# Second normalisation transposed by DMA on SyncE's queue alone, with the second half's loads and stores on GpSimd's

### What does this kernel compute?

```python
def attn(x):                          # x: (2048, 2048) on each core, already layer-normalised
    xn = rmsnorm(x)
    out_gate = silu(xn @ Wga.T) * (xn @ Wgb.T)
    f = sigmoid(xn @ Wf.T + bf)
    z = (xn @ Wz.T) * sigmoid(xn @ Wzg.T)
    h = linear_scan(f, z)             # along the tokens
    return (out_gate * h) @ Wout.T + bout + x

def ffn(h):                           # 32 experts of rank 16, the best two of each token
    sc = h @ Wr.T
    g = softmax(sc) masked to its top 2, divided by its sum
    hU = einsum('bth,shr->btsr', h, U)
    out = einsum('bts,btsr,srh->bth', g, hU, V)
    return out * (0.9 + 0.2 * (g @ sigmoid(attr @ Wa[0])))

x = x + attn(layernorm(x))
x = x + ffn(layernorm(x))             # "second normalisation" is this layernorm
```

### What does the change do?

The 16 TensorE transposes of a chunk, and the two copies from PSUM, become one transposing DMA from `h2` to `h2T`, issued by SyncE when both halves of `h2` are written and the last chunk's H has read `h2T`. H waits for this DMA, and the next N waits for it before it writes `h2`. The stores of the output and the loads of residuals 6 to 15 go from SyncE's queue to GpSimd's. In the order of steps, T stays one projection ahead but H, G and V come one projection later than before, and a chunk follows the one before it after three projections or more in place of two. SyncE walks the steps, and issues the loads of gated blocks 2 and 3 ahead of the first T and at chunk 8's first projection.

```diff
-    last = -2
+    last = -3
     for c in range(NC):
-        at = max(w.index((c, ND - 1)) + 2, last + 2)
+        at = max(w.index((c, ND - 1)) + 2, last + 3)
         last = at
-        steps += [((at - 1, -1), ("N", c, 0)), ((at, 1), ("T", c, 0)), ((at + 1, 2), ("H", c, 0)),
-                  ((at + 4, 3), ("G", c, 0)), ((at + 5, 4), ("V", c, 0))]
+        steps += [((at - 1, -1), ("N", c, 0)), ((at, 1), ("T", c, 0)), ((at + 2, 2), ("H", c, 0)),
+                  ((at + 5, 3), ("G", c, 0)), ((at + 6, 4), ("V", c, 0))]
...
             e.wait_ge(p_w, 16)
             load_gt(2)
-            for c in range(NC):
-                if c == 6:
+            for kind, c, n in STEPS:
+                if kind == "T":
+                    e.wait_ge(a_h2, c + 1)
+                    e.wait_ge(d_h2, c + 1)
+                    if c:
+                        e.wait_ge(p_hu, c)
+                    e.dma_start_transpose(out=h2T.rearrange("p (k t) -> p k t", t=128), in_=h2).then_inc(l_h2T, 16)
+                elif kind == "W" and (c, n) == (8, 0):
                     e.wait_ge(p_w, 32)
                     load_gt(3)
-                i = c % XSLOT
-                e.wait_ge(d_ring, ring_at[("V", c, ND - 1)])
-                e.dma_start(out=out_h[c * 128:(c + 1) * 128, :], in_=X[i]).then_inc(s_out[i], 16)
-                if c + XSLOT < NC:
-                    load_X(c + XSLOT)
...
         @block.gpsimd
...
+            for c in range(NC):
+                i = c % XSLOT
+                e.wait_ge(d_ring, ring_at[("V", c, ND - 1)])
+                e.dma_start(out=out_h[c * 128:(c + 1) * 128, :], in_=X[i]).then_inc(s_out[i], 16)
+                if c + XSLOT < NC:
+                    e.wait_ge(s_out[i], 16 * (c // XSLOT + 1))
+                    e.dma_start(out=X[i], in_=x_h[(c + XSLOT) * 128:(c + XSLOT + 1) * 128, :]).then_inc(l_X2[i], 16)
...
         @block.tensor
...
-                elif kind == "T":
...
-                    for k in range(KD):
-                        mm = e.transpose(psb[6 + k // 8][:, (k % 8) * 128:(k % 8 + 1) * 128], h2[:, k * 128:(k + 1) * 128], idbf[:])
-                        if k % 8 == 7:
-                            mm.then_inc(p_t2, 1)
                 elif kind == "H":
-                    e.wait_ge(a_t2, c + 1)
-                    e.wait_ge(d_t2, c + 1)
+                    e.wait_ge(l_h2T, 16 * (c + 1))
...
         @block.scalar
...
                     if c:
-                        e.wait_ge(p_t2, 2 * c)
+                        e.wait_ge(l_h2T, 16 * c)
                     e.activation(h2[:, 0:D // 2], X[c % XSLOT][:, 0:D // 2], AF.Identity, bias=w[:, 5:6],
...
-                elif kind == "T":
...
-                    e.activation(h2T[:, 0:D // 2], psb[6][:, :], AF.Identity).then_inc(a_t2, 1)
```

More of the change, by code:

```diff
@@ L208, in build_program @@
     l_wo = [sem(f"l_wo{n}") for n in range(ND)]
-    l_u, l_v = sem("l_u"), sem("l_v")
+    l_u, l_v, l_h2T = sem("l_u"), sem("l_v"), sem("l_h2T")
     s_gt = [sem(f"s_gt{i}") for i in range(4)]
@@ L212, in build_program @@
     l_X = [sem(f"l_X{i}") for i in range(XSLOT)]
+    l_X2 = [sem(f"l_X2_{i}") for i in range(XSLOT)]
     s_out = [sem(f"s_out{i}") for i in range(XSLOT)]
[L214 to L217, removed]
+    p_aw, p_t1, p_proj, p_prod, p_w, p_sc, p_hu, p_g, p_v = map(
+        sem, ("p_aw", "p_t1", "p_proj", "p_prod", "p_w", "p_sc", "p_hu", "p_g", "p_v"))
+    a_aw, a_ln, a_xn, a_ev1, a_grp, a_copy, a_fn, a_pre, a_r2, a_h2, a_sc, a_exp, a_gt, a_step = map(
+        sem, ("a_aw", "a_ln", "a_xn", "a_ev1", "a_grp", "a_copy", "a_fn", "a_pre", "a_r2", "a_h2", "a_sc", "a_exp",
               "a_gt", "a_step"))
-    d_wab, d_var, d_q, d_xn, d_ev1, d_grp, d_tsum, d_add, d_fn, d_scan, d_gated, d_ring, d_var2, d_nb2, d_h2, d_t2, d_negm, \
+    d_wab, d_var, d_q, d_xn, d_ev1, d_grp, d_tsum, d_add, d_fn, d_scan, d_gated, d_ring, d_var2, d_nb2, d_h2, d_negm, \
         d_gu, d_step = map(
             sem, ("d_wab", "d_var", "d_q", "d_xn", "d_ev1", "d_grp", "d_tsum", "d_add", "d_fn", "d_scan", "d_gated", "d_ring",
-                  "d_var2", "d_nb2", "d_h2", "d_t2", "d_negm", "d_gu", "d_step"))
+                  "d_var2", "d_nb2", "d_h2", "d_negm", "d_gu", "d_step"))
     g_tsum, g_wsum = sem("g_tsum"), sem("g_wsum")
@@ L298, in load_X @@
             def load_X(c):
-                i = c % XSLOT
-                if c >= XSLOT:
-                    e.wait_ge(s_out[i], 16 * (c // XSLOT))
-                e.dma_start(out=X[i], in_=x_h[c * 128:(c + 1) * 128, :]).then_inc(l_X[i], 16)
+                e.dma_start(out=X[c], in_=x_h[c * 128:(c + 1) * 128, :]).then_inc(l_X[c], 16)
             def load_wo(n):
@@ L351, in _ @@
             load_gt(2)
-            for c in range(NC):
-                if c == 6:
+            for kind, c, n in STEPS:
[6 more added lines that the diff above has]
+                elif kind == "W" and (c, n) == (8, 0):
                     e.wait_ge(p_w, 32)
                     load_gt(3)
-                i = c % XSLOT
-                e.wait_ge(d_ring, ring_at[("V", c, ND - 1)])
-                e.dma_start(out=out_h[c * 128:(c + 1) * 128, :], in_=X[i]).then_inc(s_out[i], 16)
-                if c + XSLOT < NC:
-                    load_X(c + XSLOT)
-            for i in range(XSLOT):
-                e.wait_ge(s_out[i], 16 * len(range(i, NC, XSLOT)))
         @block.gpsimd
@@ L430, in _ @@
                     e.dma_start(out=vb_h[:, w], in_=v_h[:, w]).then_inc(l_vb, 16)
+            for c in range(NC):
[5 more added lines that the diff above has]
+                    e.dma_start(out=X[i], in_=x_h[(c + XSLOT) * 128:(c + XSLOT + 1) * 128, :]).then_inc(l_X2[i], 16)
+            for i in range(XSLOT):
+                e.wait_ge(s_out[i], 16 * len(range(i, NC, XSLOT)))
         @block.tensor
@@ L707, in _ @@
                     if c:
-                        e.wait_ge(p_t2, 2 * c)
+                        e.wait_ge(l_h2T, 16 * c)
                     e.activation(h2[:, 0:D // 2], X[c % XSLOT][:, 0:D // 2], AF.Identity, bias=w[:, 5:6],
                                  scale=w[:, 4:5]).then_inc(a_h2, 1)
-                elif kind == "T":
-                    e.wait_ge(p_t2, 2 * c + 1)
-                    if c:
-                        e.wait_ge(p_hu, c)
-                    e.activation(h2T[:, 0:D // 2], psb[6][:, :], AF.Identity).then_inc(a_t2, 1)
                 elif kind == "H":
@@ L913, in _ @@
                     if n == 0:
-                        e.wait_ge(l_X[c % XSLOT], 16 * (c // XSLOT + 1))
+                        if c < XSLOT:
+                            e.wait_ge(l_X[c], 16)
+                        else:
+                            e.wait_ge(l_X2[c % XSLOT], 16 * (c // XSLOT))
                     e.scalar_tensor_tensor(xs, xs, pp[:, c:c + 1], ps[wbanks[r % WB]][:, :], ALU.mult, ALU.add).then_inc(d_ring, 1)
```

### Where does the old version spend its time?

The page is one execution under the profiler, slowest core; times in us unless marked ns, Lnnn a source line. Parts: engine busy times, 40 slices in busy tenths (PEclk is TensorE's granted clock), DMA queues, the critical chain, the costliest instruction groups (busy, mean ns, idle before and its releaser), DMA issues.

```text
span 1434.4 us, 20570 instructions; the slowest of 8 cores (1428.6 to 1434.4 us)
## 1 busy us (share of the span) xinstructions
PE 1371.7 (96%) x6930; PEld 638.1 (44%) x6930; DVE 712.1 (50%) x1230; ACT 447.1 (31%) x780; POOL 407.1 (28%) x254
## 2 busy tenths in 40 slices
PE   1899999999999999999999999999999999999996
PEld 1444444444444444444444444444444545444443
DVE  5566441562364266147336515623534665555554
ACT  3555523223232321323323232232222332323221
POOL 2006253635353444435353525345000000000000
PEclk9999999999999999999999999999999999999998
DMA  9922052535344444535352513231189134413102
GB/s 252 234 81 70 8 96 45 84 67 80 63 69 94 61 72 78 85 46 94 67 89 44 104 30 59 48 67 34 59 286 344 75 143 153 170 65 118 59 31 88
DMA packets 35189, 136.78 MB, mean 95 GB/s; under 512 B 4368, under 2 KB 12688, under 8 KB 28048
## 3 DMA queue, kind: packets, MB, share of 16 engines
q0 software_dynamic: 15264, 54.70, 24.2%
q1 hardware_dynamic: 19824, 80.77, 16.2%
HBM read 164.97 MB, written 37.75 MB: 141 GB/s over the span
## 4 chain that ended last, share of the span: by engine, by line
PE 87%; DVE 5%; issue 3%; ACT 2%; DMA 1%; POOL 0%; SPq 0%; DVEq 0%; ACTq 0%; POOLq 0%
PE ps L471 54%; PE ps L520 16%; PE ps L458 8%; PE ps L553 4%; PE ps L572 4%; DMA wat_s<-wat 1%; PE ps L533 1%; DVE mid L877 1%; DVE bst L744 1%; DVE tmp L865 1%; PE ps L441 1%; DVE mid L788 1%; PE ps L546 0%; DVE mid L781 0%; ACT xn L604 0%
## 5 line engine op out<-in xcount | busy, mean ns | idle before, releaser
L471 PE MATMUL ps<-xn,ring 128*128 128x512 bf16 x2240 | 506.3, 379 | 6.2 <-ACT tmp L660 5.5
L471 PE MATMUL ps<-tsum,ring 128*128 128x512 bf16 x1680 | 387.1, 380 | 2.9 <-POOL ring L387 2.5
L865 DVE TENSOR_TENSOR tmp<-tmp,ps 128x512 f32<-128x512 f32 x210 | 143.8, 685 | 436.8 <-PE ps L471 436.7
L471 PEld LDWEIGHTS ps<-xn,ring 128*128 128x128 bf16 x2240 | 218.0, 98 | 273.4 <-issue 12.5
L471 PEld LDWEIGHTS ps<-tsum,ring 128*128 128x128 bf16 x1680 | 164.6, 98 | 203.0 <-issue 7.3
L660 ACT ACTIVATE tmp<-ps 128x512 f32<-128x512 f32 x210 | 124.5, 596 | 371.0 <-PE ps L471 370.1
L379 POOL DMA_DIRECT2D ring<-wp x70 | 38.7, 555 | 476.7 <-PE ps L471 436.6
L458 PE MATMUL ps<-xn,ring 128*128 128x512 bf16 x640 | 142.4, 382 | 2.8 <-ACT xn L604 2.7
L877 DVE TENSOR_TENSOR mid<-mid,tmp 128x512 bf16<-128x512 bf16 x84 | 99.3, 1182 | 14.5 <-DVE tmp L865 14.5
L458 PEld LDWEIGHTS ps<-xn,ring 128*128 128x128 bf16 x640 | 62.3, 98 | 77.4 <-issue 6.7
L520 PE MATMUL ps<-xn 128*128 128x512 bf16 x384 | 86.5, 384 | 3.1 <-ACT ps L697 3.1
(11 more groups left out here) (104 smaller groups left out, 1009.4 us busy)
## 6 DMA issues: line engine op xcount, KB each, us to landing
ring<-wp POOLq DMA_DIRECT2D x80, 512.0 KB, 8.8
tsum<-x SPq DMA_DIRECT2D x16, 1024.0 KB, 12.2
ring<-x SPq DMA_DIRECT2D x10, 1024.0 KB, 5.2
out<-ring SPq DMA_DIRECT2D x10, 1024.0 KB, 3.9
gt<-mid SPq DMA_DIRECT2D x64, 128.0 KB, 2.8
wob<-wo POOLq DMA_DIRECT2D x16, 512.0 KB, 12.8
tmp<-x SPq DMA_DIRECT2D x6, 1024.0 KB, 14.9
xn<-wob SPq DMA_DIRECT2D x12, 512.0 KB, 15.1
```

Of the source, the lines that this page charges most:

```text
L471: mm = e.matmul(ps[bank][:, :], wpart(s, fixed[p])[:, k * 128:(k + 1) * 128], moving[p][h][:, k * 512:(k + 1) * 512], start=(first and k = ...
L865: e.tensor_tensor(dst, dst, ps[bank][:, :], ALU.add).then_inc(d_add, 1)
```

### How fast was the old version?

| | |
|---|---|
| time, median of 3 runs | 1435.12 us (1434.4 to 1436.21) |
| the profiled execution: its own time | 1436.0 us |
| its span, slowest of 8 cores | 1434.4 us (cores 1428.6 to 1434.4) |
| TensorE matmul busy | 1371.7 us (96% of the span) |
| VectorE / ScalarE / GpSimd busy | 712.1 / 447.1 / 407.1 us |
| chain that ended last | TensorE 87%, VectorE 5%, issue 3%, ScalarE 2%, DMA 1% |
| of it, transposes of the second normalisation (L533) | 1% |
| SyncE's DMA queue | 80.77 MB, 16.2% of the 16 engines' span |
| GpSimd's DMA queue | 54.70 MB, 24.2% |

### What happened to the run time?

The edit hardly moved the run time (+0.18%).

| | before | after |
|---|---|---|
| time, median of 14 runs each | 1436.08 us | 1438.03 us |
| ratio after / before | | 1.0018, 95% interval 1.0011 to 1.0026 |
| span, slowest core of the profiled execution | 1434.4 us | 1435.9 us |
| TensorE matmul busy | 1371.7 us | 1357.3 us |
| matmuls | 6930 | 6674 |

The change made the kernel slower by about 2 us, although TensorE does 14.4 us less. The profiled execution of the changed kernel took 1437.64 us.

A forecast was written before the change was run, and what follows sets the result against it. TensorE was taken to bound the second half; -13.4 us of transposes, +10 at chunk 0, +1 in the tail and +0.5 for the last store gave about -2 us: 1433 us, range 1424 to 1475.

The forecast's parts named there:

- The gain: Second half, TensorE: taking out the transposes of the first fifteen chunks, 0.89 us each, saves 13.4 us.
- Chunk 0's transpose stands behind the load of the third gated block: Chunk 0's scores, SyncE's queue: TensorE waits about 8 us, then 2 us more in a slower expert product: 10 us.
- The transposing transfer takes about 4 us and hides within three projections: Chunks in between: a transpose put at 4 us is hidden if it lands within about 10 us.
- The rival that I priced highest: Transposes take 15 us beside loads and stores, 75 us of waits, near 1510 us; chance of slower overall 0.37.
- an estimate of 21 us for sixteen: One chunk's transpose: sixteen 128x128 blocks by DMA in a row at 1309 ns each, 21 us; no row bears on it.
- The last chunk loses about 1 us: Tail: the last transpose and its copies become a transfer of 4 us or more, costing about 1 us.
- The last store moves to GpSimd's queue: Kernel end: issuing the last store from GpSimd's queue costs perhaps 0.5 us.

### Why was the prediction wrong in direction?

I forecast 1433 us, a little faster, from four terms; the kernel became about 2 us slower. The main cause of the measured outcome is that the transposes' gain was eaten by two costs of about 10 and 6 us, neither of which belongs to the transposing itself. The first I had in the sum at its size. The second I had as half a microsecond, and that step failed.

- **The gain: TensorE loses fifteen times 0.89 us of transposes, 13.4 us.** Right. With both costs taken out (chunk 0's transpose ahead of the 2 MB load, the last two stores on SyncE's queue) the kernel took 1421.8 us against 1436.3 before, 14.5 us less; the interval of the ratio, 0.9883 to 0.9940, is 9 to 17 us, and the 12.4 us that my sum gives without the two costs lie in it.
- **Chunk 0's transpose stands behind the load of the third gated block: 8 us of waiting and 2 us of lower clock.** Right in mechanism and in the sum, but the size of the wait came out by some luck. I had 4.3 us for the rest of the load and 4 us for the transpose behind it. On the slowest core the load landed 9.1 us after its issue in place of 7.7, 5.9 us after TensorE had come to a stop, and the transpose 1.8 us after the load: one part was too small, the other too large, and they cancel. In the changed kernel TensorE waited 7.3 to 8.3 us there on the eight cores, the granted clock from 1110 to 1130 us was 0.78, a mean of the two levels of 1.2 and 2.4 GHz, and the product with U after the idle time took 5.46 us in place of 3.46. Issuing this transpose ahead of the load brought the kernel from 2.0 us above the one before to 8.6 below, 10.6 us in all. The wait for the sixteenth projection, which delays the issue too, was the small part: with the transpose behind that wait but ahead of the load, 1.4 us of waiting were left and the kernel took 1430.49 us. The Trainium skill's page "DMA: Bandwidth & Descriptors" says under "Queues, rings and completion order" that each DMA engine takes descriptors in ring order; the trace agrees, with 10.47 us to landing behind the 2 MB and 4.41 us ahead of it.
- **The transposing transfer takes about 4 us and hides within three projections.** Right: a median of 4.3 us from issue to landing, and from 1134 to 1393 us TensorE was busy 259.00 of 259.00 us; even chunk 6's transpose, which landed 11.7 us after its issue behind a 2 MB load, made TensorE wait for nothing. That one needed more than the 10 us of three projections: a product with V stood between them too, and its scores came 13.8 us after its issue. The rival that I priced highest, 15 us a transpose and a time near 1510 us, did not come about. The Trainium skill's page "VectorE: DVE Perf Modes", section "The three transpose paths", gives 1309 ns for one block, from which I had worked out an estimate of 21 us for sixteen. The multiplication does not hold here: sixteen blocks in one transfer landed in 4.3 us; no run times a single block.
- **The last chunk loses about 1 us.** Right in size: from the last projection to the last addition the changed kernel takes 1425.3 - 1393.6 = 31.7 us, of which 7.3 us are scores, product with U and product with V of other chunks that came ahead of that projection before (0.39 + 3.46 + 3.45); the kernel before takes 1430.1 - 1406.6 = 23.5 us. The difference is 0.9 us. The wait for the transpose itself is 8.6 us, but 5.0 us of waiting, 1.87 us of transposes and their copies were there before.
- **The last store moves to GpSimd's queue, perhaps 0.5 us.** This is the step that failed: it cost about 6 us. I took the end of the kernel to be the store's landing, as it is when SyncE issues the last store, and looked only at what the issue adds (0.5 us, which the trace shows). But the span ended 10.6 us after the last addition on every core, against 4.3 before. Moving the second half's loads and stores to GpSimd in the kernel before, and nothing else, took 1441.84 us against 1436.3; putting the last two stores of the changed kernel back on SyncE took 1432.1 us. And where SyncE made these two stores but GpSimd waited for them as its last act, the time was 1438.05 us again. So GpSimd's program needs about 5 us after its last wait to come to its end. In the kernel before that was hidden, because GpSimd had nothing to do after the first half (no row of it after 1050 us).

The costs add up on the medians: with the last two stores back on SyncE alone the changed kernel took 5.9 us less (1432.1 against 1438.03), with chunk 0's transpose ahead of the load alone 10.3 us less (1427.69), with both 16.2 us less (1421.8). A gain of 14.5 us against 10.3 and 5.9 us of costs makes +1.7 us, and +1.95 us were measured. With 6 us for the last term in place of 0.5 my sum would have come to +3.6 us: the right direction.

What stays open: what GpSimd does between its last wait and the end. No row covers that time, and no run split it. It is not the landing of its stores, and in the steady part GpSimd went on about half a microsecond after a landing that it waited for.

### What carries over to other kernels?

Before moving work to another engine's queue, look at which engine will finish last with it: the end of a program is not the landing of its last transfer, and an engine that was idle late in the kernel may have an ending that has never been seen; the last wait and the last store belong on an engine whose ending is known to be short. A short transfer that the main engine needs soon must not be issued behind a large load in the same queue, even when nobody needs that load soon; one change of order in the issuing engine's list was worth 10 us here. Where the need is far enough off the same place is free: behind the next such load a transpose whose scores came 13.8 us after its issue landed after 11.7 us and cost nothing. And when a change takes busy time off the bottleneck and the time does not follow, look at the full stretch first: here the middle was without a gap, so only the two edges could hold the loss.

### What did the runs show of the hardware that was not expected?

- GpSimd's program ended about 5 us after its last wait was satisfied: the gap from the last addition to the span's end was 10.5 to 10.7 us with GpSimd's store last, 9.4 to 9.7 us with only a wait of GpSimd last, and 4.2 to 4.4 us with SyncE last, on all eight cores of each kernel.
- One transposing transfer of 128 by 2048 bf16 within SBUF, 512 KB, landed 4.3 us after its issue (the median of sixteen), while a plain store of 1 MB issued by SyncE took 3.9 us in the kernel before. It moves in small packets: in the tail of the changed kernel 2080 packets carried the 0.52 MB of SyncE's queue, about 250 bytes each.
- After TensorE had stood still for 8 us at chunk 0 the product with U took 5.46 us, and the granted clock of that stretch was 0.78; after 1.4 us of standing still at the same place it took 3.46 us, as in the steady part.
